# A ViT tower on one core: the merged stage between image groups reordered, and one maximum moved ahead of a residual on VectorE

## What was changed

The merged stage's order is written out anew on PE, ACT and DVE, with other PSUM banks; the combine of the old group is spread to the stage's end, and the first attention pieces of the new group start inside the last expert. The combine writes a new tile `fin`, not `hres`. The logits of the first two images are held in `cexp[2]` and `cexp[3]`. In the dispatch, `disp_maxT` of the last half image goes in front of `disp_d` of the one before it. The core of the diff (PE's list complete, as far as a merged stage runs it; of ACT and DVE the parts at the stage's ends):

```diff
 # buffers and banks
+            ("fin", [P, 2, R, D], f32))              # comb_fin writes fin[:, b % 2], stored from there
         def xT_bank(b, comb):
-            return bank(0) if comb or b % 2 == 0 else bank(7)
+            if comb:
+                return bank(1) if b == 1 else bank(0)
+            return bank(0) if b % 2 == 0 else bank(7)
         def av_bank(b, comb):
-            return bank(2) if comb and b < G - 1 else bank(6)
+            return bank(1) if comb and b < G - 1 else bank(6)
+        def logits_sb(b):
+            return cexp[:, b + 2, :, :] if b < 2 else lsb[:, b - 2, :, :]
 # PE, attention(g, prev), the lines of a merged stage
-    comb_out(prev, 0, 0); attn_xT(g, 0); comb_out(prev, 0, 1); attn_g(g, 0)
-    comb_cT(prev, 1, 0..1); attn_v(g, 0); comb_cT(prev, 1, 2..3); comb_fin(prev, 0); attn_xT(g, 1)
-    for b in range(G):
-        attn_scores(g, b); comb_out(prev, b + 1, 0); attn_pT(g, b - 1); attn_g(g, b + 1)
-        comb_out(prev, b + 1, 1); attn_out(g, b - 1); comb_cT(prev, b + 2, 0..1); comb_fin(prev, b + 1)
-        attn_v(g, b + 1); comb_cT(prev, b + 2, 2..3); attn_xT(g, b + 2)
-    comb_fcls(prev); disp_yT(g, 0); attn_pT(g, 3); disp_logits(g, 0); attn_out(g, 3)
-    disp_logits(g, 1); disp_lT(g, 0)                  # in group()
+    attn_xT(g, 0); attn_xT(g, 1); comb_out(prev, 0, 0); attn_g(g, 0); comb_out(prev, 0, 1)
+    attn_scores(g, 0); comb_cT(prev, 1, 0..1); attn_v(g, 0); comb_cT(prev, 1, 2..3)
+    attn_g(g, 1); comb_fin(prev, 0); attn_pT(g, 0); comb_out(prev, 1, 0); attn_xT(g, 2)
+    attn_scores(g, 1); attn_out(g, 0); attn_v(g, 1); comb_out(prev, 1, 1); attn_pT(g, 1)
+    attn_g(g, 2); comb_fin(prev, 1); comb_cT(prev, 2, 0..1); attn_xT(g, 3)
+    attn_scores(g, 2); comb_cT(prev, 2, 2..3); attn_out(g, 1); attn_v(g, 2)
+    comb_out(prev, 2, 0); attn_pT(g, 2); attn_g(g, 3); comb_out(prev, 2, 1)
+    attn_scores(g, 3); comb_cT(prev, 3, 0..1); comb_fin(prev, 2); attn_out(g, 2); attn_v(g, 3)
+    comb_cT(prev, 3, 2..3); disp_yT(g, 0); comb_out(prev, 3, 0); attn_pT(g, 3); disp_logits(g, 0)
+    comb_out(prev, 3, 1); disp_logits(g, 1); comb_fcls(prev); comb_fin(prev, 3); disp_lT(g, 0)
+    attn_out(g, 3)
 # ACT: root of the layer norm in halves, the first inside the last expert
+                            if j == 4 and odd and final and not last:
+                                root1(g + 1, 0)
...
-                        expert_hi(g, e)
+                        if last or not (final and odd):
+                            expert_hi(g, e)             # the last one: after attn_front(g, 0)
 # DVE, last expert
+                            if j == 3 and final and odd and not last:
+                                tokens_var(g + 1, 0)
+                            if j == 5 and final and odd and not last:
+                                tokens_rstd(g + 1, 0)
+                                dve.wait_ge(hidden_ready, (g * E + E - 1) * J + J // 2)
+                                attn_xhat(g + 1, 0, None)
+                                attn_xhat(g + 1, 1, None)
...
+                        if final and odd:
+                            for k in range(E // 2 - 1):
+                                comb_cT(g, 0, k, not last)
                         expert_sum(g, e)
                         if final and odd:
                             comb_cls(0)
-                            for k in range(E // 2):
-                                comb_cT(g, 0, k, not last)
+                            comb_cT(g, 0, E // 2 - 1, not last)
...                                                     # the last expert_lo: after attn_front(g, 0)
 # DVE, dispatch
                     if i == IT - 3:
                         disp_slots(g, i)
+                        disp_maxT(g, i + 2, link)
                         disp_d(g, i + 1)
-                        disp_maxT(g, i + 2, link)
```

More of the change, by code:

```diff
@@ L104, in vit_tower @@
             ("first_p", [P, 2, R * D], f32), ("x_p", [P, CH, R * D], f32), ("acc_s", [P, 2, 2, R * D], f32))
-        pT_hi, pT_lo, prob = phase(
-            ("pT_hi", [P, R, NQ], f32r), ("pT_lo", [P, R, NQ], f32r), ("prob", [P, 2, R, NT], f32))
+        pT_hi, pT_lo, prob, fin = phase(
+            ("pT_hi", [P, R, NQ], f32r), ("pT_lo", [P, R, NQ], f32r), ("prob", [P, 2, R, NT], f32),
+            ("fin", [P, 2, R, D], f32))
         cexp = keep("cexp", [P, G, R, M])
@@ L317, in vit_tower @@
         fin_done = sem("fin_done")
-        out_stored = [sem(f"out_stored{b}") for b in range(G)]
+        out_stored = [sem(f"out_stored{k}") for k in range(2)]
         fcls_ready = sem("fcls_ready")
@@ L436, in _ @@
             over_groups(sp, group)
-            for b in range(G):
-                sp.wait_ge(out_stored[b], 16 * NG)
+            for k in range(2):
+                sp.wait_ge(out_stored[k], 32 * NG + 1)
             sp.wait_ge(cls_stored, 16 * NG + 1)
@@ L446, in _ @@
             pool.sem_inc(w2_split, 2)
-            for s in (eo_summed, cls_stored):
+            for s in (eo_summed, cls_stored, *out_stored):
                 pool.sem_inc(s, 1)
@@ L609, in _, with attn_xT @@
             pe.wait_ge(dve_setup, 9)
-            def attn_xT(g, b, comb):
-                n = g * G + b
+            def attn_xT(g, b, prev):
+                n, comb = g * G + b, prev is not None
                 pe.wait_ge(xhat_ready, n + 1)
[L615 to L618, removed]
+                if comb and b < 2:
+                    pe.wait_ge(cT_split, prev * G * E // 2 + b + 1)
+                if comb and b >= 2:
+                    pe.wait_ge(pT_split, n - 1)
                 if not comb and b >= 2:
@@ L625, in attn_xT, with attn_g @@
                 m.then_inc(xT_ready, 1)
-            def attn_g(g, b):
+            def attn_g(g, b, comb):
                 n, k = g * G + b, b % 2
-                pe.wait_ge(xT_split, n + 1)
+                pe.wait_ge(xT_split, n + 2 if comb and b == 0 else n + 1)
+                if comb and b >= 2:
+                    pe.wait_ge(h_ready, n - 1)
                 for c2 in range(C):
@@ L664, in attn_pT @@
                 pe.wait_ge(prob_ready, n + 1)
-                if comb and b < 2:
-                    pe.wait_ge(xT_split, n + 3)
+                if comb and b in (1, 2):
+                    pe.wait_ge(xT_split, n + 2)
+                if comb and b == G - 1:
+                    pe.wait_ge(cT_split, (g * G - 1) * E // 2 + E // 2 - 1)
                 for r in range(R):
@@ L675, in attn_out @@
                 pe.wait_ge(pT_split, n + 1)
-                pe.wait_ge(v_split, n + 2 if comb and b < G - 1 else n + 1)
+                pe.wait_ge(v_split, n + 1)
                 if b >= 1:
@@ L822, in comb_fin, with comb_fcls @@
                 m.then_inc(fin_ready, 1)
-            def comb_fcls(g):
-                pe.wait_ge(fin_done, (g + 1) * G)
+            def comb_fcls(g, attn):
+                if not attn:
+                    pe.wait_ge(fin_done, (g + 1) * G)
+                pe.wait_ge(outT_copied, (g + 1) * G * C)
                 for c in range(C):
-                    m = transpose(bank(7)[0:G, c * P:(c + 1) * P], ocls[:, c, :])
+                    m = transpose(fcls_bank(attn)[:, c * P:(c + 1) * P], ocls[:, c, :])
                 m.then_inc(fcls_ready, 1)
@@ L846, in attention @@
                     comb_cT(prev, 1, 3, True)
+                attn_g(g, 1, comb)
+                if comb:
                     comb_fin(prev, 0, True)
[L848 to L872, removed]
@@ L873, in attention @@
-                if comb:
-                    comb_fcls(prev)
+                attn_pT(g, 0, comb)
+                if comb:
+                    comb_out(prev, 1, 0, True)
+                attn_xT(g, 2, prev)
+                attn_scores(g, 1)
+                attn_out(g, 0, comb)
+                attn_v(g, 1)
+                if comb:
+                    comb_out(prev, 1, 1, True)
+                attn_pT(g, 1, comb)
+                attn_g(g, 2, comb)
+                if comb:
+                    comb_fin(prev, 1, True)
+                    comb_cT(prev, 2, 0, True)
+                    comb_cT(prev, 2, 1, True)
@@ new lines, in attention @@
+                attn_xT(g, 3, prev)
+                attn_scores(g, 2)
+                if comb:
+                    comb_cT(prev, 2, 2, True)
+                    comb_cT(prev, 2, 3, True)
+                attn_out(g, 1, comb)
+                attn_v(g, 2)
+                if comb:
+                    comb_out(prev, 2, 0, True)
+                attn_pT(g, 2, comb)
+                attn_g(g, 3, comb)
+                if comb:
+                    comb_out(prev, 2, 1, True)
+                attn_scores(g, 3)
@@ L875, in attention @@
+                if comb:
+                    comb_cT(prev, 3, 0, True)
+                    comb_cT(prev, 3, 1, True)
+                    comb_fin(prev, 2, True)
+                attn_out(g, 2, comb)
+                attn_v(g, 3)
+                if comb:
```

(192 more changed lines are left out.)

105 lines of the change are left out of this document (36 added, 69 removed).

## What the kernel has to compute

```python
h = _L0_tok_ref(x, scharr)                       # gray, two 3x3 edge filters, |.|, sum / 2
h = concatenate([cls_tok, h], axis=1)
h = h + _L0_attn_ref(_layernorm(h), WQ, WK, WV)  # masked softmax(q k^T) v
h = h + _L0_ffn_ref(_layernorm(h), ...)
# _L0_ffn_ref:
logits = einsum('bnd,esd->bnes', xn, sn)
dispatch = softmax(logits, axis=1)               # over tokens
combine = softmax(logits.reshape(b, n, e * s))   # over slots
slots = einsum('bnd,bnes->besd', xn, dispatch)
eo = gelu(slots @ w1 + b1) @ w2 + b2             # for each expert
out = einsum('bmd,bnm->bnd', eo.reshape(b, e * s, D), combine)
```

## The kernel as it stood

| | before |
|---|---|
| time, median of 3 runs | 1467.91 us (1467.39 to 1470.8) |
| the profiled execution's own time | 1470.99 us |
| its span in the trace | 1469.2 us |
| PE busy | 1332.2 us, 91% |
| DVE busy | 1008.4 us, 69% |
| ACT busy | 828.4 us, 56% |
| granted TensorE clock, mean | 0.958 |

### Profiler output for the unedited kernel

One profiled execution on the slowest core, in us unless ns is written; L12 is line 12 of the kernel. 1 busy time (PEld: TensorE's weight loads), 2 busy tenths in 40 slices (PEclk: granted clock), 3 DMA queues, 4 the chain that ended last, 5 costly groups with the idle time before them and its releaser, 6 DMA issues.

```text
span 1469.2 us, 25635 instructions
## 1 busy us (share of the span) xinstructions
PE 1332.2 (91%) x8205; PEld 1173.7 (80%) x8205; DVE 1008.4 (69%) x1913; ACT 828.4 (56%) x1659; POOL 393.0 (27%) x315
## 2 busy tenths in 40 slices
PE   5877989999897789999988798999989788999998
PEld 4766768888896668888888676888889666888888
DVE  6667968777865786777766586777776587544433
ACT  3145866556443776555544487565544487655542
POOL 0002125444102014444301112444410211444420
PEclk9789999999998999999999798999999899999999
DMA  4000024343100003434200002434400001333310
GB/s 152 22 1 1 1 71 143 99 128 120 41 16 16 1 29 117 128 110 133 85 8 23 2 1 83 136 103 128 126 26 23 8 1 36 108 89 103 97 40 30
DMA packets 90401, 94.98 MB, mean 65 GB/s; under 512 B 6804, under 2 KB 82120, under 8 KB 90312
## 3 DMA queue, kind: packets, MB, share of 16 engines
q1 hardware_dynamic: 90312, 93.90, 20.8%
HBM read 86.03 MB, written 4.21 MB: 61 GB/s over the span
## 4 chain that ended last, share of the span: by engine, by line
PE 72%; DVE 15%; ACT 6%; issue 5%; SPq 1%; DMA 1%; POOL 0%; DVEq 0%; ACTq 0%; POOLq 0%
PE ps L520 23%; PE ps L522 21%; PE ps L521 21%; PE ps L525 5%; PE ps L539 2%; DVE d_lo L1328 2%; DVE tmx L1649 1%; ACT d_hi L942 1%; ACT dT L1111 1%; DVE cT_lo L1328 1%; DVE slot_lo L1680 1%; DVE dT L1665 1%; DVE yT_lo L1328 1%; DVE hres L1580 1%; DVE sm L1552 1%
## 5 line engine op out<-in xcount | busy, mean ns | idle before, releaser
L520 PE MATMUL ps<-w_hi,hT_lo 128*128 128x256 f32 x1024 | 294.3, 287 | 2.8 <-DVE hT_lo L1328 1.5
L522 PE MATMUL ps<-w_hi,hT_hi 128*128 128x256 f32 x1024 | 290.1, 283 | 0.0
L521 PE MATMUL ps<-w_lo,hT_hi 128*128 128x256 f32 x1024 | 289.7, 283 | 0.0
L475 POOL TENSOR_TENSOR w_lo<-w_in,w_hi 128x512 fp32r<-128x512 f32 x128 | 165.0, 1290 | 291.4 <-ACT w_hi L942 291.4
L1139 ACT ACTIVATE ps<-ps,b1T 128x512 f32<-128x512 f32 x256 | 167.9, 656 | 126.3 <-PE ps L522 126.2
L480 POOL TENSOR_TENSOR w_lo<-w_in,w_hi 128x512 fp32r<-128x512 f32 x128 | 165.8, 1295 | 248.8 <-DVE w_hi L1694 248.8
L1328 DVE TENSOR_TENSOR hT_lo<-ps,hT_hi 128x512 fp32r<-128x512 f32 x256 | 173.9, 687 | 84.9 <-ACT hT_hi L942 74.2
L520 PEld LDWEIGHTS ps<-w_hi,hT_lo 128*128 128x128 f32 x1024 | 195.5, 191 | 26.5 <-DVE eo_f L1701 11.4
L520 PE MATMUL ps<-slot_hi,w_lo 128*128 (+1 forms) x512 | 205.6, 402 | 1.8 <-DVE slot_lo L1680 1.7
L522 PE MATMUL ps<-slot_hi,w_hi 128*128 (+1 forms) x512 | 204.2, 399 | 0.0
L521 PE MATMUL ps<-slot_lo,w_hi 128*128 (+1 forms) x512 | 203.4, 397 | 0.0
(11 more groups left out here) (279 smaller groups left out, 2848.3 us busy)
## 6 DMA issues: line engine op xcount, KB each, us to landing
w_in<-in_L_ffn_w_dram SPq DMA_DIRECT2D x256, 256.0 KB, 2.9
xrow<-in_x_dram SPq DMA_DIRECT2D x14, 768.0 KB, 5.0
b_b<-in_L_ffn_b_dram SPq DMA_DIRECT2D x32, 128.0 KB, 3.0
out_dram<-hres SPq DMA_DIRECT2D x16, 256.0 KB, 2.0
gray<-gray SPq DMA_DIRECT2D x28, 112.0 KB, 2.4
x_p<-in_x_dram SPq DMA_DIRECT2D x2, 768.0 KB, 4.7
sn_n<-n_L_ffn_slot_embeds_dram SPq DMA_DIRECT2D x1, 1024.0 KB, 9.2
gray<-gray SPq DMA_DIRECT2D x28, 15.0 KB, 2.1
```

Source lines behind the costliest of these rows:

```text
L475: nc.gpsimd.tensor_tensor(w1_lo[:, q, :, :], w1_in[:, q % 2, :, :], w1_hi[:, q, :, :].bitcast(f32), ALU.subtract).then_inc(w1_split, 1)
L520: nc.tensor.matmul(o, w_lo, x_hi, start=first, stop=False, skip_group_check=shared)
L521: nc.tensor.matmul(o, w_hi, x_lo, start=False, stop=False, skip_group_check=shared)
L522: return nc.tensor.matmul(o, w_hi, x_hi, start=False, stop=last, skip_group_check=shared)
```

## Timing with the edit

The edit hardly moved the run time (-0.47%).

The changed kernel takes 1460.2 us, median of 9 runs (1459.3 to 1465.36), against 1469.16 us before, median of 9 runs. The ratio is 0.9953, 95% interval 0.9939 to 0.9966: faster by about 7 to 9 us, where 1447 us, 21 us less, had been forecast. The profiled execution took 1463.24 us, its span is 1461.4 us, its mean granted clock 0.965.

What follows compares the result with a forecast made beforehand. PE was taken to bound the kernel; per merged stage, 2.5 us at the start, 5 us of waits and 2 us of clock, less 2.5 us of new waits, gave 7 us, 21 us for three: 1447 us, 1431 to 1463.

Steps and rivals of the forecast that it cites:

- The first attention: The first group's attention, run without an old group's combine beside it: the forecast took its change as nothing.
- The end of the merged stage: Stage's end: PE's waits of 3.5 us for pT_lo and 2.3 us for y should nearly go, 5 us.
- 5 us of waits: End of each merged stage: PE's waits for pT_lo and y should nearly go, saving 5 us.
- 2 us of clock: Merged stage: a PE that stands less should lose less granted clock, say 2 us.
- 2.5 us of new waits: Merged stage's rewritten order: new waits put at 2.5 us, as the nearly full middle could only get worse.
- The strongest way to a slower time: Merged stage's middle: later masks, exponentials and transposes open 3 us waits for four images, 12 us against 9.5 gained; 1475 us.
- The moved maximum: Dispatch: the maximum over tokens moved in front of the residuals on DVE, taken as nothing.
- The start of the merged stage: Three residuals ahead of the expert sum and two images' transposes fill PE's 3.6 us gap before cT_lo: 2.5 us.
- The last combine: The combine behind the last group: the forecast took its change as nothing.

## Looking back

### Why the prediction was wrong in size and right in direction

The forecast was 21 us less, all of it from the three merged stages; 7 to 9 us less were measured. The main cause of the shortfall is that the rewritten list also runs in the first attention, which has no old group's combine beside it: with the old order there alone, the changed kernel takes 1449.56 us, ratio 0.9875 instead of 0.9953, so the new order costs 0.78%, 11 us, in that one place. The second cause is that the new order of the merged stage's middle and end, forecast at 13.5 us for three stages, gained nothing that shows.

On the other side, the early start of the merged stage is worth 0.76%, 11 us (without it the changed kernel's ratio is 1.0029), and the maximum moved in front of the residuals, which the forecast put at nothing, takes 0.45% when it is moved alone in the old kernel (ratio 0.9955, 0.9937 to 0.9973). With the maximum put back the changed kernel is slower than before: 1475.96 us, ratio 1.0053 (1.0031 to 1.0074). So it was luck that the direction came out right: it hung on a term that wasn't counted.

- **The first attention, taken as nothing, is a step that failed.** `attention` is one function for the merged stages and for the first group, which has no old group to combine. The new list puts the transposes of an image's probabilities close behind its scores and lets the combine fill the time of mask and exponential. Without the combine PE stands there: 7.8 us in four waits for the probabilities, 3.8 us for the projections' residuals, where there was no such wait before, and more at the low clock. From the first token transposes to the first slots matmul it takes 73.47 us instead of 57.47, and 59.59 us with the old order alone. These 14 to 16 us in the traces are most of the 18 us that the three merged stages and the dispatches behind them gained.
- **The end of the merged stage is the other.** There the forecast took 5 us of waits and 2 us of clock against 2.5 us of new waits, 4.5 us net a stage. With the early start taken out and the first attention in the old order, so that of the rewritten stage only middle and end are new, the three stages take 288.99 us, and 288.40 us before. What was forecast for the clock came: the same matmuls keep PE busy 7.1 us less, 2.4 us a stage (mean granted clock 0.95, 0.91 and 0.91 for 0.93, 0.90 and 0.91). The waits didn't: PE's gaps grew by 7.7 us, 2.6 us a stage, where they should have shrunk by 2.5. The filled gaps came back as others, so the term that was too small is the 2.5 us of new waits; it measured about 7.6 us if the 5 us were saved in full. In the first stage of the changed kernel PE waits 3.1 us for the last image's combine residuals and 5.3 us for the residual of y, where it waited 2.7 us. That residual stands in DVE's list behind a maximum, and at two of the three stages this maximum waits out the turn of the group loop as well. With the residual in front of the maximum the wait is 3.0 us, and the kernel took 1456.2 us, an interval that overlaps the changed kernel's.
- **The strongest way to a slower time** had the right mechanism in the wrong place. It saw each image's mask and exponential open a wait of 3 us in the merged stage's middle. The middle nearly held (PE busy 23.76 and 23.53 of 26 us, 24.81 and 24.70 before); the four waits came in the first attention, 7.8 us in all and 3.4 us at most, once and not in three stages.
- **The moved maximum, taken as nothing, is worth as much as the measured net change.** It looked like an exchange of two small pieces on an engine busy 69%. But it stands in the chain to the last dispatch weights, for which PE waited 1.8 to 3.6 us in each dispatch, and behind the residuals it ran beside GpSimd's weight split, where two operations on 4 values took 0.77 and 1.21 us instead of 0.16 each. With it in front, that wait is at most 0.5 us. The first expert matmuls behind it ran at a granted clock of 0.73 in two groups and of 0.93 and 0.94 in the others; with the exchange it was 1.00 in all four, in the old kernel and in the changed one.
- **The start of the merged stage, forecast at 2.5 us a stage,** held: the stage is 4.0 us shorter by it and the expert in front 1.3 us longer, 2.7 us net by the traces. By the times it is 3.7 us a stage (1472.78 us without it, 1460.2 us with it, ratios 1.0029 and 0.9953), and 2.8 us where the first attention has the old order (ratios 0.9933 and 0.9875).
- **The last combine, taken as nothing,** is 2.9 us shorter. Three of its first four residuals no longer stand behind the expert sum, and PE's wait for them falls from 1.6 to 0.3 us; the rest went with a higher clock (0.97 for 0.93). The old kernel with only the maximum moved took 38.25 us there with the code of before, so up to 1.5 us of it may be scatter.

What stays open: why putting the maximum back costs the changed kernel 15 us where moving it saves the old one 7 us. In the traces it isn't in the dispatches and experts, where the exchange is worth 9.3 us in the changed kernel and 10.2 us in the old one. It is in the merged stages, whose code the exchange leaves alone: with the maximum in front they are 3.1 us shorter in the changed kernel and 3.6 us longer in the old one, with nearly the same gaps: the same matmuls kept PE busy 2.7 us less there and 3.8 us more here. Each figure is from one profiled execution, and no run shows why that time differed.

### What to carry to other kernels

Before forecasting a reordered function, list every place that runs it: an order that hides a chain under a partner's work exposes the chain where the partner is missing; with the old list for the one call without a partner this change came to 1449.56 us instead of 1460.2 us. Price a moved small operation by the wait that its chain ends, by what runs beside it in its new and old place, and by what follows that wait, the clock included, not by its own length. A gap that gets filled is only gained if the next operand's producer also comes earlier; look for what stands ahead of it in that engine's list.

### What the runs showed of the hardware

Small VectorE operations with two inputs in SBUF stretched beside a GpSimd one. In the kernel of before, `tneg` and `tdl`, 0.16 us each when alone, took 0.77 and 1.21 us; `tneg` ended at 196.59 us, as GpSimd's first split did (196.57 us), and `tdl` at 197.83 us, as its second did (195.28 + 2.54 = 197.82 us); the reduction from PSUM ahead of them ran in its usual 1.28 us. The Trainium skill, page "SBUF — State Buffer", section "Who interferes with whom", says that a VectorE instruction with two SBUF inputs contends with a GpSimd instruction that reads SBUF, that the ports they share are an exclusive lock and that issue order decides who blocks. The trace agrees: each of the two began after a GpSimd operation had begun and ended with it.

The turn of the group loop costs VectorE 2.8 to 3.1 us in the changed kernel and those made from it: between its last instruction of one turn and its first of the next it waits for nothing that the profile shows (2.87 and 2.77 us at the two turns of the changed kernel, 2.88 us with the residual first). Where the list runs on without a turn, into the first and into the last group, the same two instructions follow each other with no such gap (146.75 and 146.89 us; 1167.12 and 1167.22 us). The Trainium skill, page "Runtime: NRT & Kernel Launch", section "Instruction fetch mechanics", says that a taken branch whose target isn't in the window at hand must first fetch it; the gap fits that, but no run here separates the fetch from the rest of the turn.

How long PE waited in front of the experts doesn't alone give the clock behind the wait. Behind 1.8 us of waiting for the dispatch weights (second and third group before, three groups of the changed kernel with the maximum put back) the first expert matmuls ran in part at the lower level (1.2 GHz), at a mean granted clock of 0.73 to 0.75, and took 11.0 to 11.3 us; in that kernel's last group, behind 2.0 us, it was 0.88 and 9.5 us. Behind waits of 3.4 and 3.6 us (first and last group before) the clock was 0.94 and 0.93 and they took 9.7 and 9.95 us. Behind waits of at most 0.5 us (all groups with the maximum in front) they took 8.9 to 9.3 us, at 2.4 GHz throughout.
